# A graph network's attention logits: one fp32 product in place of three bf16 products

## The diff under test

Three `NT`-column bf16 parts are no longer made, and the tile `als_bf` is gone. The one-hot is written as fp32 over the whole `onehot` region instead of as bf16 over its first half. Each tile has one fp32 product with `als_n`, the unsplit logits.

```diff
-        als_bf = sb("als_bf", [P, 3 * NT], BF16)
...
-        hot_bf = onehot.rearrange("p a b -> p (a b)")[:, 0:BE // 2].bitcast(BF16)\
-            .rearrange("p (h a b) -> p h a b", h=2, b=D)
+        hot = onehot.rearrange("p (h a) b -> p h a b", h=2)
...
-                        for part in range(3):
-                            last = mm(PS[:, o:o + NT], hot_bf[:, h, j, :], als_bf[:, part * NT:(part + 1) * NT],
-                                      start=(part == 0), stop=(part == 2))
+                        last = mm(PS[:, o:o + NT], hot[:, h, j, :], als_n, start=True, stop=True)
...
-                step(copy(rstd_n, als_n))
-                in_parts([als_bf[:, q * NT:(q + 1) * NT] for q in range(3)], rstd_n)
...
-                    ts(hot_bf[:, h, :, :].rearrange("p a b -> p (a b)"), PS[:, h * 1024:(h + 1) * 1024], iota_col[:],
+                    ts(hot[:, h, :, :].rearrange("p a b -> p (a b)"), PS[:, h * 1024:(h + 1) * 1024], iota_col[:],
                        None, ALU.is_equal).then_inc(lo_hot[h], 1)
```

## The program it belongs to

```python
h = x @ W
al_s = h @ a_src
al_d = h @ a_dst
al_e = ea_full @ We @ a_edge
alpha = jax.nn.leaky_relu(al_s[s] + al_d[d] + al_e, 0.2)
amax = jax.ops.segment_max(alpha, d, num_segments=n)
ex = jnp.exp(alpha - amax[d])
denom = jax.ops.segment_sum(ex, d, num_segments=n)
coef = ex / (denom[d] + 1e-16)
out = jax.ops.segment_sum(h[s] * coef[:, None], d, num_segments=n)
```

## Baseline

| what | value |
|---|---|
| time, median of 3 | 8121.44 us |
| the profiled execution, time | 8125.99 us |
| the profiled execution, span | 8124.3 us |
| PE busy (matmul) / PEld busy (weight load) | 5020.1 / 3316.5 us |
| DVE (VectorE) busy | 5110.4 us |
| POOL (GpSimd) busy | 4894.3 us |
| ACT (ScalarE) busy | 2000.1 us |
| line 1646, the bf16 products, PE | 347.1 us, 7056 products |
| line 2380, the one-hot, DVE | 380.5 us, 294 times |
| line 2392, the pick, DVE | 463.2 us, 2352 times |

### One profiled run, no edit

The page is one execution under the profiler, slowest core; times in us unless marked ns, Lnnn a source line. Parts: engine busy times, 40 slices in busy tenths (PEclk is TensorE's granted clock), DMA queues, the critical chain, the costliest instruction groups (busy, mean ns, idle before and its releaser), DMA issues.

```text
span 8124.3 us, 101845 instructions
## 1 busy us (share of the span) xinstructions
PE 5020.1 (62%) x25982; PEld 3316.5 (41%) x25982; DVE 5110.4 (63%) x17152; ACT 2000.1 (25%) x3703; POOL 4894.3 (60%) x5045
## 2 busy tenths in 40 slices
PE   5555556666557777699999872542673543654532
PEld 3444443333334444354444442542443533434532
DVE  7787567777659898810000395853697843787744
ACT  6666654334416666610000000000100000000000
POOL 6777747777647777500000377777677776777774
PEclk8877777777668787799999855765656756557756
DMA  6555557777515555588888523321233321234321
GB/s 179 163 156 154 155 156 203 196 203 199 145 37 203 200 206 205 204 279 291 282 292 289 185 76 117 119 67 37 70 114 107 116 55 39 78 114 122 94 53 32
DMA packets 728901, 1216.87 MB, mean 150 GB/s; under 512 B 109340, under 2 KB 547085, under 8 KB 714832
## 3 DMA queue, kind: packets, MB, share of 16 engines
q1 hardware_dynamic: 552716, 847.76, 31.2%
q0 software_dynamic: 161120, 311.32, 14.8%
q10 hardware_dynamic: 14688, 53.48, 1.7%
HBM read 865.31 MB, written 346.85 MB: 149 GB/s over the span
## 4 chain that ended last, share of the span: by engine, by line
POOL 50%; PE 19%; issue 18%; DVE 10%; ACT 1%; DMA 1%; DVEq 0%; SPq 0%; POOLq 0%; ACTq 0%
POOL RO L1008 27%; POOL RO L978 18%; PE PS L1533 13%; PE PS L1488 3%; POOL nd L991 2%; POOL at_first L984 2%; DVE shared L2099 2%; DVE acc L1969 2%; DVE cut_row L2099 1%; DVE bn L2098 1%; PE PS L1468 1%; DVE RO L1945 1%; POOL acc L1025 1%; PE PS L1360 0%; PE PS L1333 0%
## 5 line engine op out<-in xcount | busy, mean ns | idle before, releaser
L1008 POOL DMA_INDIRECT RO<-table,src_t x2346 | 2246.1, 957 | 1999.8 <-DMA table<-H 1240.6
L978 POOL DMA_INDIRECT RO<-table,src_t x2346 | 2306.2, 983 | 1019.2 <-issue 747.5
L1969 DVE TENSOR_TENSOR acc<-acc,PS 128x128 f32 x3910 | 1092.7, 279 | 1158.8 <-PE PS L1573 759.3
L1573 PE MATMUL PS<-RO 128*128 128x128 f32 x3060 | 690.0, 416 | 1167.5 <-DMA RO<-table,src_t 1142.6
L1573 PEld LDWEIGHTS PS<-RO 128*128 128x128 f32 x3060 | 637.6, 317 | 1212.5 <-DMA RO<-table,src_t 1189.2
L2198 DVE TENSOR_SCALAR RO<-PS,loc_t,shared 128x128 f32<-128x128 f32 x2346 | 940.6, 402 | 0.6
L1488 PE MATMUL PS<-RO 128*128 128x128 f32 x3128 | 612.9, 377 | 399.1 <-DMA RO<-table,src_t 384.7
L1488 PEld LDWEIGHTS PS<-RO 128*128 128x128 f32 x3128 | 590.0, 287 | 484.3 <-DMA RO<-table,src_t 458.0
L1273 ACT ACTIVATE small<-small 128x49 f32<-128x49 f32 x3 | 0.7, 246 | 2021.5 <-DVE small L2444 2021.5
L1133 ACT ACTIVATE H<-PS 128x392 f32<-128x392 f32 x784 | 392.5, 501 | 387.3 <-PE PS L1468 381.1
L1646 PEld LDWEIGHTS PS<-als_bf,RO 128*128 128x128 bf16 x7056 | 308.4, 119 | 427.0 <-DVE RO L2380 270.0
(11 more groups left out here) (403 smaller groups left out, 8828.8 us busy)
## 6 DMA issues: line engine op xcount, KB each, us to landing
GT<-adjacency SPq DMA_DIRECT2D x126, 1792.0 KB, 7.2
adjacency<-H SPq DMA_DIRECT2D x98, 1568.0 KB
RO<-adjacency SPq DMA_DIRECT2D x42, 1792.0 KB, 7.3
RO<-table,src_t POOLq DMA_INDIRECT x4692, 3.1
staged<-RO ACTq DMA_DIRECT2D x102, 512.0 KB
H<-staged SPq DMA_DIRECT2D x102, 512.0 KB
soft_rows<-shared SPq DMA_DIRECT2D x196, 256.0 KB
H<-soft_rows SPq DMA_DIRECT2D x98, 512.0 KB, 3.9
```

The costliest lines, as they stand in the source:

```text
L978: pool.indirect_dma_start(rows[:, h * HT + j, :], None, table[k % 2], at(src_t[:, t:t + 1]))\
L1008: pool.indirect_dma_start(rows[:, g % 2 * HT + j, :], None, table[k % 2], at(src_t[:, t:t + 1]))\
L1573: last = mm(PS[:, o:o + D], block[:, j * D:(j + 1) * D], onehot[:, h * HT + j, :], start=True, stop=True)
L1969: tt(at, at, window_at(k, c, j), ALU.add).then_inc(added[h], 1 if j < n - 1 else HT - n + 1)
```

## Measured

The kernel now needs 5.2% more time.

The changed kernel takes 8543.87 us (median of 8, 8537.84 to 8552.92) beside 8123.33 us for the kernel before in the same sessions (median of 8): 420.5 us more, a ratio of 1.0517, 95% interval 1.0505 to 1.0528. Its profiled execution has a span of 8546.1 us beside 8124.3.

What follows compares the result with a forecast made beforehand. The prediction took GpSimd's gathers and scatters to bound the kernel around the change; loop growth of 0 to 30 us a layer would be swallowed by slack, so the sum on the path was 0: 8121 us, range 8108 to 8138.

Steps and rivals of the forecast that it cites:

- the price of an fp32 product: TensorE in the logit loop: 0.22 us each with weight load, so eight take 1.8 us and the half step 2.8 us.
- the term for the growth of the loop: First attention layer's logit loop and the other two: 0 to 0.3 us over 98 half steps, 0 to 30 us a layer.
- Its way to slower: Loop's fp32 load and product do not overlap, 0.33 us a pair, half step 3.7 us: 8305 us; chance of slower 0.09.
- the cost of 128 columns as an upper bound for 49: TensorE's loop products: 49 columns cost at most the 0.22 us of 128; if less, VectorE goes on setting the pace.
- GpSimd bound the stretch before: Around the first layer's logit loop, GpSimd's gathers, scatters and gaps set the end, nothing of TensorE or VectorE.
- VectorE's one-hot stayed at 1.28 us: In the loop, VectorE writes the same 128x1024 one-hot from PSUM, its time expected to stay at 1.28 us.
- The slack: Behind the loop VectorE idles for the exponential, 51.0 us in the first layer, about 30 in each other; growth swallowed.
- What the dropped split saved: Ahead of the loop, six small operations in each layer go; any gain is swallowed, 0 on the path.
- The clock: TensorE in the loop: fp32 products priced at the same clock as before, 0.22 us each.

## Looking back

### Why the prediction was wrong

**The cause of the loss.** Each fp32 product is two instructions, and 16 of them take 3.65 us in a half step at a clock of 0.50, three times the 1.18 us of the 24 bf16 ones. With the spread TensorE's half step goes from 2.2 to 4.54 us. That is over VectorE's 2.68 us, so the loop grows by 182 us in each of the three attention layers. Behind the loop VectorE had been idle for the exponential for 51, 30 and 30 us; that slack takes up part of the growth, and the remaining 435 us go onto GpSimd's path. GpSimd stands 449.9 us for the late weighted sums, its gathers become 31 us shorter, and 420.5 us were measured. With half of the fp32 products left out the kernel took 8126 us, as before; with a quarter left out, 8286 us; with four and eight bf16 products a tile added on top, 9021 and 9408 us. With the wider fp32 one-hot but the three bf16 products kept it took 8125.5 us, as before. So the loss is TensorE's length in the loop beyond a slack.

**The step that failed** is the price of an fp32 product, and with it the term for the growth of the loop, put at 0 to 30 us a layer where 182 us came. The prediction divided 3.55 us by the 16 of a timeline row of the kernel before and took 0.22 us for a product. The 16 were instructions. That line gives one product to each of eight tiles, so the price was 0.44 us, and eight products cost 3.6 us and not 1.8. The page of before had it: its row for the same line counts 3128 instructions for 2 layers x 782 tiles = 1564 products (782 of the 784 tiles hold edges).

```profile
L1488 PE MATMUL PS<-RO 128*128 128x128 f32 x3128 | 612.9, 377 | 399.1 <-DMA RO<-table,src_t 384.7
```

With 3.6 us and the 0.95 us that the changed kernel takes from the start of a spread to the next burst (4708.56 - 4707.61), the half step is 4.55 us, and the prediction's own reckoning (98 half steps, less the slack) gives 8121 + 438 = 8559 us, 0.2% over what was measured. Its way to slower had load and product one after the other, 0.33 us for the two, a loop over VectorE's pace and growth past the slack: 8305 us. That path to the end is the one that came, with a price still too low (0.44 us) and another reason: load and product do overlap, as the rows have an instruction with its load every 0.22 us. A chance of 0.09 for slower was far too small.

**The columns do not set the price.** The prediction took the cost of 128 columns as an upper bound for 49. At the same clock, 16 instructions of 128 columns take 3.55 us and 16 of 49 columns 3.65 us: nothing is saved. In the changed kernel the fp32 weight load of 128 columns has a median of 333 ns, the bf16 one before had 119 ns, both at 0.50. This points to the weight load as what the loop pays for. But the loads come every 0.22 us, so they overlap each other, and no run changed the load alone: it is not shown. The Trainium skill, "TensorE: Matmul & The Clock Gate", section "Weight-path perf modes — Fast Weight Load (FWL) and DoubleRow", says that the fast load comes on by itself for 128 weights of a type other than fp32. The two load times above, 119 and 333 ns, agree with it. The Trainium skill, "FP8 and Floating Point Precision", section "TensorE Precision Notes", has a true fp32 product make four passes through the array; the trace shows two instructions for a product, and what each does inside is not seen.

**What held.** GpSimd bound the stretch before. VectorE's one-hot stayed at 1.28 us, and the one-hot in fp32 alone measured 8125.5 beside 8124.6 us. The slack was real and of the size that was read: with four of eight tiles VectorE's wait for the exponential went down by 40 us from 111.8, for about 3 x 16 us of longer loops, and the end did not move. What the dropped split saved could not show either way.

**The clock** is part of the price, and the prediction took it as given. Before, the loop ran at 0.50 with TensorE about four fifths busy (197 of 250 us); with eleven bf16 products for a tile, after one to three bursts of 88 products that took 3.65 to 3.85 us each, it ran at 1.00, 57 of 60 us busy, with 2.39 us for such a burst; with fp32 products, alone or with bf16 ones between, it stayed at 0.50 at 100% busy. In the weighted sums of the changed kernel 16 fp32 instructions of 128 columns took 3.75 us at 0.50 and, in a burst soon after, 2.02 us at 1.00, so they can run at the upper level. At that price the changed loop's half step would take TensorE 2.0 + 0.6 = 2.6 us, an estimate (the 0.6 is the spread at 1.00). That is beside VectorE's 2.68 us, and even 0.3 us more would stay within the slack of 30 us a layer; no run reached it. The Trainium skill, "TensorE: Matmul & The Clock Gate", section "What's actually happening", has the clock released by activity of the array. The loop of eleven bf16 products agrees. The fp32 loop does not, as far as its rows tell: TensorE is busy for 250 of 250 us and the clock stays at 0.50. Why it stays low is open.

### What to carry to other kernels

Before a row's time is divided by its count, tie the count to the source: how many products does the line make, and how many instructions does the row have? Here 16 fp32 instructions of 49 columns took as long as 16 of 128 (3.65 and 3.55 us), and 8 products in fp32 took three times as long as 24 in bf16 (3.65 and 1.18 us). Where an engine off the path has slack, compare two numbers ahead of the change, its new length for a step against the engine that paces the loop, and the growth over all steps against the slack: beyond it nearly every microsecond arrives at the end (here 420.5 of 435).

### What was not expected of the hardware

- Eleven products for a tile cost hardly more time than three (8133.8 beside 8124.6 us), as the clock went from 0.50 to 1.00 and a bf16 instruction of 49 columns from 0.042 us to 0.025 (the length of a burst less its last instruction, by the others: (1.18 - 0.22) / 23 and (2.39 - 0.18) / 87).
- TensorE busy for 160 of 160 us with fp32 and bf16 products mixed was still granted 0.50.
- GpSimd's gathers of 0.94 us took up to 2.39 us beside VectorE's scans of 784 columns; with GpSimd waiting during the scans the longest was 0.995 us. The two coincide in time; no run moved the scans alone.
